# Row maxima, auxiliary rows and the rotation's sums placed anew in a fused decoder layer

### Which function is being tuned?

```python
qkv = x @ w_qkv + b_qkv                      # 16 heads of 32
q = q * cos + rotate_half(q) * sin           # k likewise
logits = einsum('bhqd,bhkd->bhqk', q, k) / sqrt(hd)   # then causal mask
attn = einsum('bhqk,bhkd->bhqd', softmax(logits), v) @ w_o + b_o
x = layernorm(x + attn)
# per expert e, rows whose token id falls to e:
y = (silu(x @ W[e].T) * (x @ W[e].T)) @ W[e]
x = layernorm(x + y)
w, _ = top_k(x @ W_gate.T, 2)
x = layernorm(x + relu(x @ W_up.T) @ W_down.T + sum(softmax(w)) * (x @ W_expert))
```

### Which lines change?

The twelve row maxima of a step, which stood in units 4 to 11 with two each in units 4 to 7, now stand in units 0 to 4 and 6 to 12, one each. The auxiliary transposes and ScalarE's copy of them come ahead of unit 14 of the same step instead of behind unit 15, and use the banks C in that order. The rotation's sum and its rest (sum minus rounded part) are computed on GpSimd. The projections, ScalarE's copies, VectorE's half swaps, the transposes of x, the output projections, the third weighted sum, the layer norm's moments and the residual rows move to other units, and the second half of v is, except in g = 1, projected behind unit 15.

```diff
--- before.py
+++ after.py
@@ -261,7 +261,7 @@
 
 
         A_FIRST = "xxxxqkvvqk" + "qkv"
-        A_STEPS = "qkv" + "xxxx" + "qkv" + "qkv" + "qkv" + "oooo"
+        A_STEPS = "qkv" + "xxxx" + "qkv" + "qkv" + "qk" + "oooo" + "v"
         A_LAST = "qkv" + "p" * ((E + 1) * KT) + "oooo"
 
         def copied_by_act(uses):
@@ -273,13 +273,13 @@
         A_AT = {1: 0, 2: TT + 3, 3: TT + 6, 4: TT + 9}
 
         def at_qkv(g, c):
-            return A_AT[g] + c
+            return A_BATCH - 1 if g == G and c == 2 else A_AT[g] + c
 
         def at_x(tt):
             return 3 + tt
 
         def at_out(b, tt):
-            return (3 + (E + 1) * KT if isinstance(b, int) and b == NB - 1 else A_BATCH - TT) + tt
+            return (3 + (E + 1) * KT if isinstance(b, int) and b == NB - 1 else A_BATCH - 1 - TT) + tt
 
         def at_prep(n):
             return 3 + n
@@ -314,10 +314,11 @@
             return b * (G // 2) + g // 2
 
         def nC_aux(s):
-            return s * (1 + J)
+            return 0 if isinstance(s, int) and s == 0 else (s - 1) * (1 + J) + 1 + AUX_UNIT
 
         def nC_score(s, j):
-            return s * (1 + J) + 1 + j
+            last = isinstance(s, int) and s == STEPS - 1
+            return s * (1 + J) + 1 + j + (1 if j >= AUX_UNIT and not last else 0)
 
         def nC_odd(n, s, g, *j):
 
@@ -339,9 +340,14 @@
 
 
 
-        PROJECT_UNIT = {0: (0, 0), 1: (0, 1), 2: (1, 0), 3: (1, 1), 5: (2, 0), 7: (2, 1)}
-        MAX_UNIT = (4, 4, 5, 5, 6, 6, 7, 7, 8, 9, 10, 11)
-        FILL_UNIT = 10
+        Q_AND_K = {0: (0, 0), 1: (0, 1), 3: (1, 0), 4: (1, 1)}
+        PROJECT_UNIT = {0: Q_AND_K | {8: (2, 0), J: (2, 1)}, 1: Q_AND_K | {6: (2, 0), 8: (2, 1)},
+                        2: Q_AND_K | {8: (2, 0), J: (2, 1)}, 3: Q_AND_K | {8: (2, 0), J: (2, 1)},
+                        4: {0: (0, 0), 1: (0, 1), 2: (1, 0), 3: (1, 1), 13: (2, 0), J: (2, 1)}}
+        MAX_UNIT = (0, 1, 2, 3, 4, 6, 7, 8, 9, 10, 11, 12)
+        X_UNIT = {10: 0, 11: 1, 12: 2, 13: 3}
+        OUT_UNIT = {5: 0, 7: 1, 9: 2, 11: 3}
+        AUX_UNIT = 14
         SWAP = list(range(HD // 2, HD)) + list(range(HD // 2))
 
         def max_units(u):
@@ -454,7 +460,8 @@
                     acts, dves = copied_by_act(older), len(older) - copied_by_act(older)
                     both = False
                 elif i < 2:
-                    acts, dves = ACT_LOOP + ACT_BATCH * b - 1 + i, DVE_LOOP + DVE_BATCH * b - 1 + i
+
+                    acts, dves = ACT_LOOP + ACT_BATCH * b - 1 + i, DVE_LOOP + DVE_BATCH * b
                     both = True
                 else:
                     older = (A_LAST if isinstance(b, int) and b == NB - 1 else A_STEPS)[:i - 1]
@@ -578,31 +585,31 @@
 
                 s = step(b, g)
                 more = STEPS if not isinstance(s, int) else STEPS - 1 - s
-                for u in range(J):
-                    if more >= 2 and u in PROJECT_UNIT:
-                        c, half = PROJECT_UNIT[u]
+                for u in range(J + 1):
+                    if more >= 2 and u in PROJECT_UNIT[g]:
+                        c, half = PROJECT_UNIT[g][u]
                         if g == 2 and u == 0:
                             pe.wait_ge(a_read, DVE_LOOP + DVE_BATCH * b + TT)
                         if c < 2:
                             project((g + 2) % G, c, step_qkv(b, g, c), half)
                         else:
                             project_v((g + 2) % G, step_qkv(b, g, c), half)
+                    if u == J:
+                        break
                     for n in prep_unit(s, u):
                         matrix_transposes(n)
+                    if u == AUX_UNIT and more >= 1:
+                        aux_transposes(s + 1, g + 1)
                     score_exp(s, g, u)
                     if more >= 1:
                         for m in max_units(u):
                             score_max(b, g + 1, m)
-                    if FILL_UNIT <= u < FILL_UNIT + TT:
-                        if g == 1 and more >= G:
-                            x_transposes(b + 1, u - FILL_UNIT, (b, at_x(u - FILL_UNIT)))
-                        if g == G:
-                            out_project(b, u - FILL_UNIT)
-                    if u in (5, 9):
+                    if g == 1 and more >= G and u in X_UNIT:
+                        x_transposes(b + 1, X_UNIT[u], (b, at_x(X_UNIT[u])))
+                    if g == G and u in OUT_UNIT:
+                        out_project(b, OUT_UNIT[u])
+                    if u in (5, 9, 13):
                         weighted(s, g, (u - 5) // 4)
-                if more >= 1:
-                    aux_transposes(s + 1, g + 1)
-                weighted(s, g, 2)
                 weighted(s, g, 3)
 
             pe.wait_ge(const_loaded, 16)
@@ -794,22 +801,20 @@
                 for u in range(J):
                     for n in prep_unit(s, u):
                         matrix_hi(n)
+                    if u == AUX_UNIT and more >= 1:
+                        aux_rows(s + 1, g + 1)
                     exp_scores(s, g, u)
                     if u == 1 and not (isinstance(s, int) and s == 0):
                         attn_round(s - 1, g - 1)
                     if more >= 2:
-                        if u in (2, 4):
-                            projected(g + 2, u // 2 - 1, step_qkv(b, g, u // 2 - 1))
-                        if u == 6:
-                            stack_hi(s + 2, g, 0)
-                        if u == 8:
+                        if u in (2, 5):
+                            projected(g + 2, u // 5, step_qkv(b, g, u // 5))
+                        if u in (8, 12):
+                            stack_hi(s + 2, g, u // 12)
+                        if u == (9 if g == 1 else J - 1):
                             projected_v(g + 2, step_qkv(b, g, 2))
-                        if u == 9:
-                            stack_hi(s + 2, g, 1)
-                    if g == 1 and more >= G and FILL_UNIT <= u < FILL_UNIT + TT:
-                        x_hi(b + 1, u - FILL_UNIT, (b, at_x(u - FILL_UNIT)))
-                if more >= 1:
-                    aux_rows(s + 1, g + 1)
+                    if g == 1 and more >= G and u in X_UNIT:
+                        x_hi(b + 1, X_UNIT[u], (b, at_x(X_UNIT[u])))
 
             def w_part_hi(g, c):
                 if c == (2 if g == 1 else 0):
@@ -914,6 +919,15 @@
                 for part, table in ((1, cos_t), (0, sin_t)):
                     a = rope[:, g % 2, c, part, :]
                     pool.tensor_tensor(a, a, table, ALU.mult).then_inc(rope_mul, 1)
+                pool.wait_ge(rope_mul, 4 * s + 2 * c + 2)
+                a = rope[:, g % 2, c, 0, :]
+                pool.tensor_tensor(a, a, rope[:, g % 2, c, 1, :], ALU.add).then_inc(rope_sum, 1)
+
+            def turned_lo(s, g, c):
+
+                pool.wait_ge(rope_hi, 2 * s + c + 1)
+                a = rope[:, g % 2, c, 0, :]
+                pool.tensor_tensor(a.bitcast(F32R), a, rope[:, g % 2, c, 1, :], ALU.subtract).then_inc(rope_lo, 1)
 
             def diagonal(s, kt):
 
@@ -928,13 +942,16 @@
                                         rows[:, tt, :], None, bounds_check=SLOTS * P - 1,
                                         oob_is_err=False).then_inc(scattered, 16)
 
-            def rows_out(b):
+            def roots(b):
 
                 pool.tensor_copy(pos_now[:], pos[:, bass.ds(b * TT, TT)]).then_inc(pos_ready, 1)
                 hold(pool, pool_passed, ln_step, LN1_OPS * b + LN1_OPS)
                 pool.tensor_scalar(var1[:], mv1[:, :, 1], EPS, None, ALU.add).then_inc(ln_var, 1)
                 pool.wait_ge(ln_var, b + 1)
                 pool.tensor_tensor(rstd1[:], var1[:], halves[:], ALU.pow).then_inc(ln_rstd, 1)
+
+            def rows_out(b):
+
                 hold(pool, pool_passed, pos_ready, b + 1)
                 for tt in range(TT):
                     row_out(b, tt)
@@ -952,10 +969,10 @@
                         row_out(b, tt - 1)
                 row_out(b, TT - 1)
 
-            def residual(b):
-                pool.wait_ge(res_loaded, 16 * b + 16)
-                for tt in range(TT):
-                    pool.tensor_tensor(rows[:, tt, 0:D], rows[:, tt, 0:D], bo[:], ALU.add).then_inc(res_ready, 1)
+            def residual(b, tt):
+                if tt == 0:
+                    pool.wait_ge(res_loaded, 16 * b + 16)
+                pool.tensor_tensor(rows[:, tt, 0:D], rows[:, tt, 0:D], bo[:], ALU.add).then_inc(res_ready, 1)
 
             def run_step(b, g):
                 s = step(b, g)
@@ -963,12 +980,20 @@
                 diagonal(s, 0)
                 if more >= 2:
                     turned(s + 2, g, 0)
+                diagonal(s, 1)
+                if more >= 2:
+                    turned_lo(s + 2, g, 0)
                     turned(s + 2, g, 1)
-                diagonal(s, 1)
+                if g in (2, 3):
+                    residual(b, 2 * g - 4)
                 diagonal(s, 2)
+                if more >= 2:
```

(50 more changed lines are left out.)

### What does the profiler show before the change?

How to read it: one execution, slowest core, us unless ns; L and a number is a source line. 1 busy time by engine, 2 the same in 40 slices (tenths; PEclk the granted TensorE clock), 3 DMA queues, 4 the chain that set the end, 5 groups by cost and what they waited for, 6 DMA issues and landing times.

```text
span 843.8 us, 14605 instructions
## 1 busy us (share of the span) xinstructions
PE 730.4 (87%) x4404; PEld 562.5 (67%) x4405; DVE 524.3 (62%) x1349; ACT 306.5 (36%) x599; POOL 223.5 (26%) x280
## 2 busy tenths in 40 slices
PE   4768989898888997988997783799999999999994
PEld 3635666566655675666664462588888888888884
DVE  3767855676766657566777553366666666666663
ACT  3324445433544425445246622122222222222221
POOL 0503223334153323352151313011111111121111
PEclk9959999999999999899999996799999999999998
DMA  8349633214142331532144512001001011011010
GB/s 246 102 103 267 165 83 95 58 41 127 47 153 51 74 89 50 162 75 66 37 149 107 218 51 75 12 24 32 29 25 37 25 37 37 25 37 37 25 38 3
DMA packets 44408, 65.73 MB, mean 78 GB/s; under 512 B 14280, under 2 KB 16328, under 8 KB 44369
## 3 DMA queue, kind: packets, MB, share of 16 engines
q1 hardware_dynamic: 39840, 56.87, 24.2%
q0 software_dynamic: 2800, 8.43, 2.7%
q10 hardware_dynamic: 1728, 0.01, 0.1%
HBM read 26.43 MB, written 14.46 MB: 48 GB/s over the span
## 4 chain that ended last, share of the span: by engine, by line
PE 74%; DVE 12%; issue 5%; ACT 4%; DMA 3%; SPq 1%; POOL 1%; DVEq 0%; POOLq 0%; ACTq 0%
PE A L443 11%; PE A L444 10%; PE A L445 10%; PE B L512 6%; PE num L547 5%; PE B L661 4%; PE den L547 4%; PE C L534 3%; DVE B L1051 3%; PE num L443 2%; PE num L445 2%; PE num L444 2%; PE C L445 2%; PE C L443 2%; PE C L444 2%
## 5 line engine op out<-in xcount | busy, mean ns | idle before, releaser
L443 PE MATMUL A<-arena 128*128 128x512 f32 (+2 forms) x472 | 178.9, 379 | 7.2 <-DVE arena L1277 2.9
L444 PE MATMUL A<-arena 128*128 128x512 f32 (+2 forms) x472 | 174.7, 370 | 0.0
L445 PE MATMUL A<-arena 128*128 128x512 f32 (+2 forms) x472 | 173.9, 368 | 0.0
L1051 DVE CUSTOM_DVE_ANT_0 B<-B,cst 128x128 f32<-128x128 f32 (+3 forms) x256 | 120.7, 511 | 20.5 <-PE B L512 20.1
L443 PEld LDWEIGHTS A<-arena 128*128 128x128 f32 x472 | 91.7, 194 | 24.8 <-issue 5.0
L512 PE MATMUL B<-arena 96*128 96x256 f32 (+2 forms) x256 | 76.7, 371 | 33.4 <-DVE mx L1051 32.6
L1277 DVE TENSOR_TENSOR arena<-B,arena 128x512 fp32r<-128x512 f32 x77 | 53.0, 688 | 80.0 <-ACT arena L865 80.0
L445 PEld LDWEIGHTS A<-arena 128*128 128x128 f32 x472 | 91.5, 194 | 15.1
L444 PEld LDWEIGHTS A<-arena 128*128 128x128 f32 x472 | 91.8, 195 | 13.5
L534 PE MATMUL C<-arena 128*128 128x256 f32 (+2 forms) x256 | 88.2, 363 | 5.0 <-ACT probsA L779 3.9
L916 POOL TENSOR_TENSOR rope<-rope,cst 128x512 f32<-128x512 f32 x64 | 81.8, 1307 | 26.2 <-DVE rope L1030 26.2
(11 more groups left out here) (153 smaller groups left out, 1310.8 us busy)
## 6 DMA issues: line engine op xcount, KB each, us to landing
arena<-rope SPq DMA_DIRECT2D x384, 64.0 KB, 2.0
probsB<-sorted_rows SPq DMA_DIRECT2D x20, 256.5 KB, 2.7
sorted_rows<-ybuf SPq DMA_DIRECT2D x20, 256.0 KB, 4.2
x_in<-in_x_dram SPq DMA_DIRECT2D x4, 1024.0 KB, 6.7
rows<-in_x_dram SPq DMA_DIRECT2D x4, 1024.0 KB, 7.1
x_in<-in_ctx_dram SPq DMA_DIRECT2D x2, 1024.0 KB, 7.8
rope<-in_ctx_dram SPq DMA_DIRECT2D x2, 1024.0 KB, 8.8
probsA<-in_L_attn_w_qkv_dram SPq DMA_DIRECT2D x2, 768.0 KB, 8.0
```

Of the source, the lines that this page charges most:

```text
L443: pe.matmul(o, l_hi, r_hi, start=first, stop=False)
L444: pe.matmul(o, l_hi, r_lo, start=False, stop=False)
L445: return pe.matmul(o, l_lo, r_hi, start=False, stop=last)
L1051: a = dve.tensor_tensor_reduce(scores, scores, mask[:, S - w:S], 1.0, -3.0e38, ALU.add, ALU.max, mx[:, qt, h:h + 1])
```

### How long did it take before?

| | |
|---|---|
| median of 3 runs | 844.69 us (844.14 to 844.76) |
| the profiled execution | 845.55 us, span 843.8 us |
| mean granted TensorE clock | 0.953 of full speed |
| TensorE matmuls busy | 730.4 us (87%) |
| VectorE busy | 524.3 us (62%) |
| ScalarE busy | 306.5 us (36%) |
| GpSimd busy | 223.5 us (26%) |
| chain that ended last | PE 74%, DVE 12%, issue 5%, ACT 4%, DMA 3% |

### What happened to the run time?

Slower: a run takes 3.7% more time than it did.

| | before | after |
|---|---|---|
| median | 844.73 us (844.14 to 845.80, 4 runs) | 876.1 us (874.69 to 877.61, 4 runs) |
| ratio to before | | 1.037 (95% interval 1.0346 to 1.0394) |
| span of the profiled execution | 843.8 us | 872.9 us |
| mean granted TensorE clock | 0.953 | 0.924 |

The account below looks back on a forecast made before the run. The prediction took TensorE, 87% busy, to set the time in the attention steps. Its terms, 24 + 17 + 3 - 33.6 - 4, gave about 6 us more: 850 us, with 828 to 862 as the range.

Parts of the forecast that it names:

- the copy: Attention steps: TensorE's score of unit 15 waits for ScalarE's auxiliary copy, 1.6 us in each of 15 steps, 24 us added.
- GpSimd's row: Ahead of the third weighted sum: five GpSimd operations and the diagonal, 7.2 us, delay TensorE 3 us in six steps, 17 us.
- The maxima's waits: Attention steps: TensorE's waits for VectorE's late row maxima, 24.6 us and 9.0 us, nearly all of 33.6 us given back.
- other waits: Attention steps: bank waits of TensorE, estimated at some 4 us given back.
- the transfers: DMA stacking of q and k, wanted at unit 0 and no longer at unit 4: mostly covered, 3 us added.
- The gain: Attention steps: nearly all of 33.6 us of waits for maxima and some 4 us of bank waits given back.
- The other side: TensorE's queued work mostly hides the copy and GpSimd's row, VectorE waits vanish, about 822 us; chance of faster 0.33.

### Why was the prediction right in direction and wrong in size?

**The main cause.** Three placements cost the 31 us and more, and no one of them is most of it: the auxiliary copy ahead of unit 14, and, in GpSimd's queue ahead of the diagonals, the rotation's sum and rest and the residual rows. With the rotation's sum and rest back on VectorE, the auxiliary rows back behind unit 15 and the residual rows back behind the last diagonal, the kernel took 0.9943 of the time of before the change instead of 1.037: together they cost 4.3%, 36 us. By differences of ratios, times 844.7 us, as each was put back in two settings:

| put back | saves |
|---|---|
| auxiliary copy behind unit 15 | 18 us (1.037 to 1.0153), 14 us (1.021 to 1.0049) |
| rotation's sum and rest on VectorE | 14 us (1.037 to 1.021), 9 us (1.0153 to 1.0049) |
| residual rows behind the last diagonal | 8 us (1.037 to 1.0279), 9 us (1.0049 to 0.9943) |

The last two are one mechanism, GpSimd's queue ahead of the diagonal that the third weighted sum needs. Of the 36 us the copy's part is 14 to 18 us and GpSimd's queue 18 to 22 us, by the order in which they are taken away. What the change gives, the spread of the maxima with the other moves, is 0.57% or 5 us. Each ratio has an interval of 0.2 to 0.5% on either side, so the shares of the small parts are good to a few us.

**The steps that failed.** The forecast was 6 us more, and 31 us were measured. In the waits of TensorE in the attention, the term that was off by most is GpSimd's row: put at 17 us, it came to 34.0 us. The maxima's waits, put at 33.6 us given back, gave 27.3 us; other waits, put at 4 us, gave 12.9 us; the copy, put at 24 us, took 25.0 us; the transfers, put at 3 us, took none. Together that is 19 us more, from 51.4 to 70.2 us. Between the two profiled executions, 29.1 us apart, the rest is 4.9 us of waits in the first 90 us of the kernel (27.7 to 32.6 us) and 5.5 us of busy time of TensorE; the sum had neither.

**The copy: the wait right, its worth less.** The prediction gave it 24 us, as the score of unit 15 needs the bank that the copy of 1.86 us reads. The trace after shows 14 waits of up to 1.8 us, 25.0 us in all. With the copy back behind unit 15 the waits for it were 0.8 us and the time fell by 14 to 18 us, less than the waits: those for GpSimd and the transfers grew.

**GpSimd's row: right mechanism, half the size.** The prediction forecast 3 us in six steps, 17 us. The trace shows 34.0 us: 3.85 us in each of those steps with g = 2 and 3, and 10.9 us that the sum had left out, about 0.7 and 1.2 us for the third and fourth sums in g = 1 and the like in the last entry's steps. The five operations took 1.26 to 1.28 us each, as priced from the products, and the row with its diagonal 6.9 us, near the 7.2 us forecast. What was wrong is the cover: the prediction set 4.3 us of ScalarE's work against the row, but TensorE ran out of work 3.1 us after the row had begun (253.20 to 256.29 us). The Trainium skill, "GPSIMD Engine Reference", section "Engine selection", says that elementwise work with two inputs takes GpSimd about twice VectorE's time. The traces agree for an operation that ran undisturbed, 0.68 or 0.69 us on VectorE and about 1.28 us on GpSimd; but in the kernel before, where GpSimd's products ran beside, the mean on VectorE was 1.25 us for a sum and 0.72 us for a rest.

**The clock: left out.** No term of the sum held it. Before, no wait of TensorE from 90 to 490 us was over 2.0 us and the granted clock there was 0.98; after, from 90 to 520 us, it was 0.92. The waits of 3.85 us with g = 2 were followed by some 9 us at 0.51, the 1.2 GHz level, those with g = 3 by 9 us at 0.81. If the clock is 0.5 when it is not 1, it was low for 16 us of 400 before and for 69 us of 430 after. An estimate from that: TensorE busy all the while would lose half, so up to 26 us more than before; waits within those stretches lose nothing, so the real loss is smaller. TensorE's busy time hints how much smaller: from one profiled execution to the other it grew, for the same 4404 matmuls, from 730.4 to 735.9 us, and the idle time from 113.4 to 137.0 us. So idle time is 23.6 us of the 29.1 us between the spans, and slower matmuls show as some 5 us net; as the ends of matmuls are modelled, that is rough. That slower matmuls cost time shows elsewhere too: with the residual rows alone put back, the profiled execution idled 6.5 us less than the changed kernel's, but at a clock of 0.913 in place of 0.924 it was busy 8.7 us longer, and its span was 2.2 us longer.

The Trainium skill, "TensorE: Matmul & The Clock Gate", section "What's actually happening", has half rate as the default of an idle array, and full rate as what activity releases. The stretch from 256 to 269 us agrees. But sixteen useless matmuls in each of the six long waits brought the matmuls behind the one with g = 2 back to 0.12 us apart and left the kernel at 875.6 us, as the clock then fell in steps that had kept it. So a loss by the clock is seen, its size per wait isn't settled, and what places it is open.

**The gain: wrong.** The prediction took back 37.6 us, nearly all of the waits for maxima. The waits did go, from 33.6 us to 6.3 us. But with the three costly placements undone the gain was 5 us. What stands in its place in the trace are the stacking transfers, which the prediction put at 3 us. In the changed kernel itself TensorE did not wait for them, which fits the forecast that the stalls would cover most of it; with the stalls away it waited 30.4 us for them, at maxima that stand in unit 0 in place of unit 4. Without the stalls, then, the spread turned waits for VectorE into waits for the transfers. Whether this wait would go with a later unit for the first maxima, and what that would save, wasn't tried.

**The other side.** The rival outcome, that queued work hides the new stalls and the kernel takes 822 us, did not occur: TensorE ran out of work at 256.3 us and stood until 260.14 us.

### What carries over to other kernels?

Work moved to an idle engine lengthens that engine's queue, and what counts is the item behind it in program order: here a 0.63 us diagonal stood behind five operations of 1.3 us and held the bottleneck engine for 3.85 us, though GpSimd was busy only 35% of the span. Before a copy is moved ahead of the last units, count what the bottleneck engine can do between the bank's hand-over and its next use; here one matmul stood against 1.86 us. And when an operation is moved earlier, look at all that feeds it, the transfers too, and price the wait that comes up when the present one goes.

### What did the runs show of the hardware?

Executions of one and the same program differed along with the granted clock: with only the residual rows put back, spans were 864.9 and 866.2 us at 0.927 and 0.928, and 871.1 and 875.1 us at 0.914 and 0.913. Equal waits were not followed by an equal clock: in the changed kernel TensorE's waits of 3.85 us were followed by 9 us at 0.50 or 0.51 in the steps with g = 2, and by 9 us at 0.81 in those with g = 3. Filling those waits with useless matmuls moved the low clock in part to other steps and did not shorten the kernel.

VectorE and GpSimd hold each other up where both run operations with two inputs in SBUF. With the rotation's sum and rest on VectorE, a rest that began while a product of GpSimd was running took 1.61 us, and one with GpSimd idle 0.69 us:

```profile
241.35 1.61 DVE L1054 TENSOR_TENSOR rope<-rope 128x512 fp32r<-128x512 f32 x1
...
245.67 0.69 DVE L1054 TENSOR_TENSOR rope<-rope 128x512 fp32r<-128x512 f32 x1
```

These two rows are from VectorE's timeline of the kernel with sum, rest and auxiliary rows put back. The long one ended 0.55 us after GpSimd's products, which ran from 239.36 to 242.41 us. A sum that began at 239.33 us, 0.03 us ahead of these products, took 0.69 us, and it was the two products that took long, 3.05 us in place of the 2.52 us of a pair elsewhere. The maxima, which read a bank of PSUM and the mask, took 0.73 us for 128x512 beside GpSimd's products (at 240.70 us) and 0.72 us without (at 244.55 us).
